# A ring of seven places for the turned blocks, own banks for the last unit, and transposes of the identity at the start

### Which function is being tuned?

```python
def layer(h, bias, Wq, Wk, Wv, bv, Wo, bo):     # bias: 2 * adj in layer 0, adj in layer 1
    q, k, v = heads(h @ Wq.T), heads(h @ Wk.T), heads(h @ Wv.T + bv)
    scores = einsum("bhqd,bhkd->bhqk", q, k) * 384 ** -0.5 + bias
    scores = where(any(scores != 0, axis=-1, keepdims=True), scores, -inf)
    p = nan_to_num(softmax(scores, axis=-1))
    return einsum("bhqk,bkhd->bqhd", p, v).reshape(b, n, 384) @ Wo.T + bo
h = relu(layernorm(x)); x = x + layer(h, 2 * adj, *weights_0)
h = relu(layernorm(x)); x = x + layer(h, adj, *weights_1)
```

### What was edited?

`blocks` gets two more places, seven pairs in all: even units use places 0 to 4, odd units 5, 6, 2, 3 and 4. So the first two pairs wait for the transfers of the unit two back, and the third pair for those of the unit before. Room comes from layer 1's value weights, which take the place of layer 0's key weights. The last unit's transposed heads go to other memory; only its tenth head still waits for the transfers of the unit before. Its heads are turned in another order, the later ones into banks of their own (the score banks, once read), and ScalarE copies eight of them, VectorE four. The output projection begins with the two products that need only the high part. Before the first rows and weights, TensorE transposes the identity 36 and then 12 times into a bank that nothing reads.

```diff
+FREED = 6
+FILLERS = (36, 12)
+LAST_ORDER = (0, 1, 2, 3, 4, 5, 6, 11, 7, 8, 9, 10)
+SCALAR_COPIES = (0, 2, 4, 6, 8, 9, 10, 11)
...
-        own_weights = [(0, n) for n in "qkvo"] + [(1, n) for n in "qkv"]
+        own_weights = [(0, n) for n in "qkvo"] + [(1, n) for n in "qk"]
         w_high = {(l, n): sb(f"w_high_{l}{n}", [P, CH, H], F32R) for l, n in own_weights}
         w_low = {(l, n): sb(f"w_low_{l}{n}", [P, CH, H], F32R) for l, n in own_weights}
+        w_high[1, "v"], w_low[1, "v"] = w_high[0, "k"], w_low[0, "k"]
...
-        blocks = sb("blocks", [P, QUADS, MOVED * TILES * TILES * HEAD])
+        PLACE = PAIR * TILES * TILES * HEAD
+        FREE_PLACES = 2
+        blocks = sb("blocks", [P, QUADS, (MOVED // PAIR + FREE_PLACES) * PLACE])
...
+        def place_of(u, pair):
+            return pair if u.k % 2 == 0 or pair >= FREE_PLACES else pair + MOVED // PAIR
+        def first_place(u):
+            return FREE_PLACES if u.k % 2 else 0
...
-            return blocks[:, :, :].rearrange("p a b -> p (a b)")[:, head * TILES * N:(head + 1) * TILES * N]
+            if head < QUADS:
+                return blocks[:, head, MOVED // PAIR * PLACE:(MOVED // PAIR + FREE_PLACES) * PLACE]
+            if head < QUADS + 2:
+                return late_staging[:, (head - QUADS) * TILES * N:(head - QUADS + 1) * TILES * N]
+            if head < QUADS + 5:
+                return bias[head - QUADS - 2][:, :, :].rearrange("p a b -> p (a b)")
+            return blocks[:, 0, 0:TILES * N]
+        def copied_last(n):
+            by = int(n not in SCALAR_COPIES)
+            return by, sum(int(m not in SCALAR_COPIES) == by for m in range(n + 1))
+        def wait_copied_last(engine, n):
+            by, count = copied_last(n)
+            engine.wait_ge(last_copied[by], count)
+        def bank_of_share(u, part):
+            if u.k == LAST:
+                return score_bank[3] if part else score_bank[1]
+            return misc_bank[BANK_OF["share"][part]]
+        def heads_of(u, part):
+            if u.k == LAST and part:
+                return score_bank[2][:, 0:N]
+            return values_bank[:, 0:(2 - part) * N]
+        def bank_of_last(n):
+            if n <= FREED:
+                return score_bank[0] if n == FREED else misc_bank[BANK_OF["last"][n % 2]]
+            return misc_bank[1] if n == FREED + 1 else score_bank[(n - FREED - 1) % GROUP]
...
+                if u.k == 0:
+                    sync.wait_ge(pool_low_done, 2)
+                places = slice(first_place(u) * PLACE, (first_place(u) + MOVED // PAIR) * PLACE)
...
-                                       blocks[of * HEAD:(of + 1) * HEAD, to, :]
+                                       blocks[of * HEAD:(of + 1) * HEAD, to, places]
...
-                    if name == "o":
+                    if name in "vo":
...
+            def copy_last(u, n):
+                if u.k < LAST or copied_last(n)[0] == 1:
+                    return
+                act.wait_ge(last_turned, n + 1)
+                if LAST_ORDER[n] == MOVED - 1:
                     wait_moved(act, u.before(1))
-                else:
+                if LAST_ORDER[n] >= MOVED:
                     act.wait_ge(heads_ready, u.before(1).count(PARTS, PARTS))
-                nc.scalar.activation(probT_of(step), misc_bank[BANK_OF["last"][step % 2]][:, :], ACT.Copy
+                nc.scalar.activation(probT_of(LAST_ORDER[n]), bank_of_last(n)[:, :], ACT.Copy
...
-                (exps, 7, 11), (copy_last, 7, 6), (copy_last, 7, 8), (copy_share, 7, 0), (copy_last, 7, 10),
-                (heads_high, 7, 0), (copy_share, 7, 1), (heads_high, 7, 1),
+                (exps, 7, 11), (copy_last, 7, 6), (copy_last, 7, 8), (copy_last, 7, 9), (copy_last, 7, 10), (copy_last, 7, 11), (copy_share, 7, 0),
+                (copy_share, 7, 1), (heads_high, 7, 0), (heads_high, 7, 1),
...
-                    if u.k > 0:
-                        wait_moved(dve, u.before(1))
-                    else:
-                        dve.wait_ge(pool_low_done, 2)
-                n = PAIR * TILES * TILES * HEAD
+                    if u.k > 1:
+                        wait_moved(dve, u.before(2))
+                    if u.k == 0:
+                        dve.wait_ge(pool_low_done, 1)
+                if pair == FREE_PLACES and u.k > 0:
+                    wait_moved(dve, u.before(1))
+                place = place_of(u, pair) * PLACE
...
-                (negate_scores, 7, 11), (copy_last, 7, 5), (result, 6, 0), (copy_last, 7, 7), (copy_last, 7, 9),
-                (share_last, 7, 0), (result, 6, 1), (share_last, 7, 1), (scale_heads, 7, 0), (copy_last, 7, 11),
-                (heads_low, 7, 0), (scale_heads, 7, 1), (heads_low, 7, 1), (result, 7, 0), (result, 7, 1),
+                (negate_scores, 7, 11), (copy_last, 7, 5), (share_last, 7, 0), (copy_last, 7, 7), (share_last, 7, 1), (result, 6, 0), (scale_heads, 7, 0), (heads_low, 7, 0), (result, 6, 1),
+                (scale_heads, 7, 1), (heads_low, 7, 1), (result, 7, 0), (result, 7, 1),
...
+            def keep_clock(u, i):
+                if u.k > 0:
+                    return
+                if i == 0:
+                    pe.wait_ge(constants_done, 3)
+                for _ in range(FILLERS[i]):
+                    nc.tensor.transpose(values_bank[:, 0:P], identity[:, :], identity[:, :])
...
+                if n < FREED:
+                    use_bank(turn_last, u, n)
+                if n == FREED:
+                    pe.wait_ge(neg_done, u.count(2 * HEADS, 2 * HEADS))
+                if n == FREED + 1:
+                    wait_copied_last(pe, FREED - 1)
+                if n == FREED + 1 + GROUP:
+                    wait_copied_last(pe, FREED)
+                transpose_head(u, step, bank_of_last(n)).then_inc(last_turned, 1)
...
-                for k in range(CH)[part_groups(part)]:
-                    for n, (r, w) in enumerate(((headsT_low, high), (headsT_high, low), (headsT_high, high))):
-                        mm = nc.tensor.matmul(misc_bank[BANK_OF["out"][i]][:, 0:H], r[:, k, where], w[:, k, :],
-                                              start=(k == 0 and n == 0), stop=(k == CH - 1 and n == 2))
+                into = misc_bank[BANK_OF["out"][i]][:, 0:H]
+                groups = range(CH)[part_groups(part)]
+                for k in groups:
+                    for n, w in enumerate((low, high)):
+                        nc.tensor.matmul(into, headsT_high[:, k, where], w[:, k, :], start=(k == 0 and n == 0), stop=False)
+                pe.wait_ge(heads_split_done, u.count(PARTS, part + 1))
+                for k in groups:
+                    mm = nc.tensor.matmul(into, headsT_low[:, k, where], high[:, k, :], start=False, stop=(k == CH - 1))
...
+                (keep_clock, 0, 0), (transpose_rows, 0, 0), (transpose_rows, 0, 1), (keep_clock, 0, 1),
...
-                (turn_last, 7, 6), (turn_last, 7, 7), (turn_last, 7, 8), (turn_last, 7, 9), (turn_last, 7, 10),
-                (end_out, 6, 1), (weigh_values, 7, 0), (turn_last, 7, 11), (spread_share, 7, 0),
-                (spread_share, 7, 1), (weigh_values, 7, 1), (begin_out, 7, 0), (end_out, 7, 0), (begin_out, 7, 1),
+                (turn_last, 7, 6), (turn_last, 7, 7), (turn_last, 7, 8), (turn_last, 7, 9), (turn_last, 7, 10), (turn_last, 7, 11), (spread_share, 7, 0), (weigh_values, 7, 0), (spread_share, 7, 1), (end_out, 6, 1),
+                (weigh_values, 7, 1), (begin_out, 7, 0), (end_out, 7, 0), (begin_out, 7, 1),
```

More of the change, by code:

```diff
@@ L524, in _ @@
             for stage, k, i in (
-                (add_half, 7, 2), (add_half, 7, 3), (add_rest, 7, 1), (add_half, 7, 4), (heads_low, 6, 0),
-                (heads_low, 6, 1), (add_half, 7, 5), (add_output_bias, 7, 0), (add_rest, 7, 2),
+                (add_half, 7, 2), (add_half, 7, 3), (add_rest, 7, 1), (add_output_bias, 7, 0), (add_half, 7, 4),
+                (heads_low, 6, 0), (heads_low, 6, 1), (add_half, 7, 5), (add_rest, 7, 2),
             ):
@@ L570, in copy_share @@
                 nc.scalar.activation(sharesT[:, groups, :].rearrange("p a n -> p (a n)"),
-                                     misc_bank[BANK_OF["share"][part]][:, 0:(2 - part) * N], ACT.Copy
+                                     bank_of_share(u, part)[:, 0:(2 - part) * N], ACT.Copy
                                      ).then_inc(sharesT_copied, 1)
@@ L611, in copy_probT @@
                                      ).then_inc(probT_copied, 1)
-            def copy_last(u, step):
-                if u.k < LAST or step % 2:
+            def copy_last(u, n):
+                if u.k < LAST or copied_last(n)[0] == 1:
                     return
-                act.wait_ge(last_turned, step + 1)
-                if step < MOVED:
+                act.wait_ge(last_turned, n + 1)
+                if LAST_ORDER[n] == MOVED - 1:
                     wait_moved(act, u.before(1))
-                else:
+                if LAST_ORDER[n] >= MOVED:
```

(65 more changed lines are left out.)

### What does the profiler show before the change?

The page is one execution under the profiler, slowest core; times in us unless marked ns, Lnnn a source line. Parts: engine busy times, 40 slices in busy tenths (PEclk is TensorE's granted clock), DMA queues, the critical chain, the costliest instruction groups (busy, mean ns, idle before and its releaser), DMA issues.

```text
span 232.6 us, 5592 instructions; the slowest of 8 cores (227.3 to 232.6 us)
## 1 busy us (share of the span) xinstructions
PE 195.3 (84%) x1712; PEld 160.9 (69%) x1712; DVE 181.4 (78%) x583; ACT 171.1 (74%) x526; POOL 170.3 (73%) x177
## 2 busy tenths in 40 slices
PE   0396996699899989988999899998999886399865
PEld 0295895696688678876789578876886675267644
DVE  2447699988999699959997899969986998155642
ACT  2716689988899898988888886898798859536240
POOL 1109989879799997998799978896888498608500
PEclk9999798599999999999999999999999999679979
DMA  5998402997389546965489229920993068900101
GB/s 143 250 291 236 109 2 47 228 248 181 103 198 249 125 124 148 256 154 135 100 221 224 50 50 243 238 61 20 237 243 93 3 147 249 281 7 0 49 22 68
DMA packets 18590, 33.93 MB, mean 146 GB/s; under 512 B 3200, under 2 KB 13184, under 8 KB 18560
## 3 DMA queue, kind: packets, MB, share of 16 engines
q1 hardware_dynamic: 18560, 33.57, 55.7%
HBM read 8.13 MB, written 1.57 MB: 42 GB/s over the span
## 4 chain that ended last, share of the span: by engine, by line
PE 23%; DVE 20%; issue 19%; SPq 18%; ACT 10%; DMA 7%; POOL 2%; DVEq 0%; ACTq 0%; POOLq 0%
SPq L351 16%; PE misc_bank L1115 8%; DVE neg L776 7%; DVE blocks L797 7%; DMA moved<-blocks 6%; ACT prob L597 5%; PE misc_bank L1158 5%; PE values_bank L1036 3%; PE misc_bank L1140 3%; DVE headsT L896 2%; PE misc_bank L1006 2%; SPq L305 1%; PE misc_bank L1088 1%; DMA rows<-x 1%; ACT qk L664 1%
## 5 line engine op out<-in xcount | busy, mean ns | idle before, releaser
L597 ACT ACTIVATE prob<-neg,guard 128x256 f32<-128x256 f32 x192 | 95.0, 499 | 3.2 <-DVE blocks L797 2.9
L433 POOL TENSOR_TENSOR half<-neg 128x512 f32<-128x512 f32 x48 | 61.3, 1287 | 14.8 <-DVE guard L776 13.4
L776 DVE CUSTOM_DVE_ANT_0 neg<-score_bank,bias 128x256 f32<-128x256 f32 x192 | 70.1, 413 | 0.7 <-PE score_bank L977 0.5
L797 DVE STREAM_TRANSPOSE blocks<-prob 128x1024 f32<-128x1024 f32 x35 | 41.8, 1223 | 12.7 <-DMA moved<-blocks 12.7
L597 ACT ACTIVATION_READ_ACCUMULATOR prob<-neg,guard 128x1 f32 x192 | 36.6, 191 | 0.0
L442 POOL TENSOR_TENSOR half<-half 128x512 f32<-128x512 f32 x24 | 31.0, 1291 | 0.7
L977 PE MATMUL score_bank<-qk 32*128 32x256 f32 (+1 forms) x408 | 28.2, 315 | 3.2 <-DVE guard L776 3.2
L1036 PE MATMUL values_bank<-moved,values 128*32 128x256 f32 x280 | 22.6, 411 | 9.7 <-DMA moved<-blocks 6.0
L977 PEld LDWEIGHTS score_bank<-qk 32*128 32x128 f32 (+1 forms) x408 | 20.3, 186 | 10.7 <-DVE guard L776 4.5
L1036 PEld LDWEIGHTS values_bank<-moved,values 128*32 128x32 f32 x280 | 9.6, 116 | 18.2 <-DMA moved<-blocks 7.5
L470 POOL TENSOR_TENSOR headsT_low<-headsT,headsT_high 128x512 fp32r<-128x512 f32 (+1 forms) x14 | 14.2, 1017 | 10.3 <-ACT headsT_high L674 10.3
(11 more groups left out here) (106 smaller groups left out, 553.6 us busy)
## 6 DMA issues: line engine op xcount, KB each, us to landing
moved<-blocks SPq DMA_DIRECT2D x112, 160.0 KB, 3.2
qk<-qk SPq DMA_DIRECT2D x28, 128.0 KB, 2.4
qk<-qk SPq DMA_DIRECT2D x28, 64.0 KB, 2.1
rows<-x SPq DMA_DIRECT2D x4, 384.0 KB, 10.3
out<-rows SPq DMA_DIRECT2D x8, 192.0 KB, 2.5
bias<-adj SPq DMA_DIRECT2D x4, 256.0 KB, 11.1
late_staging<-w0q SPq DMA_DIRECT2D x3, 192.0 KB, 5.5
blocks<-w0v SPq DMA_DIRECT2D x1, 576.0 KB, 10.2
```

The source lines that it names most:

```text
L433: nc.gpsimd.tensor_tensor(half[:, step % GROUP:step % GROUP + PAIR, :, :], n[:, :, :, 0:N // 2], n[:, :, :, N // 2:N], ALU.add).then_inc(h ...
L597: nc.scalar.activation(prob[:, (u.k * HEADS + step) % PROB, q, :], neg[:, step % NEG, q, :], ACT.Exp, scale=-1.0, bias=guard[u.k % 2][:, g ...
L776: nc.vector.tensor_tensor_reduce(out=neg[:, step % NEG, q, :], in0=score_bank[step % GROUP][:, q * N:(q + 1) * N], in1=bias[u.t][:, q, :], ...
L797: nc.vector.transpose(blocks[:, :, pair * n:(pair + 1) * n].rearrange("p a (b i) -> p b a i", i=HEAD), prob[:, at:at + PAIR, :, :].rearran ...
```

### How fast was the old version?

| what | value |
|---|---|
| median of 3 runs | 233.23 us (231.96 to 234.85) |
| the profiled execution, its own time | 234.43 us |
| its span on the slowest core | 232.6 us |
| TensorE busy | 195.3 us (84%) |
| VectorE busy | 181.4 us (78%) |
| ScalarE busy | 171.1 us (74%) |
| GpSimd busy | 170.3 us (73%) |
| chain that ended last, share on SyncE's queue | 18% |
| chain that ended last, share on TensorE | 23% |
| chain that ended last, share on VectorE | 20% |

### What was predicted before the run?

The prediction took a loop from unit to unit, 24.5 us long, to bound the kernel, not one engine. From 233.2 us it took 7 for the units, 4 at the end and 0.5 at the start: 222 us, range 216 to 229.

### Did it help?

Faster: a run takes 4.9% less time than it did.

The changed kernel takes 221.28 us (median of 4 runs, 220.96 to 222.12); the kernel before, run beside it, takes 232.59. The ratio is 0.9507, with a 95% interval of 0.9411 to 0.9603. Times are medians of all runs, ratios compare fast runs alone, without those in which the cores of one die ran longer at a lower clock. The profiled execution took 220.96 us.

The account below looks back on a forecast made before the run.

Parts of the forecast that it names:

- The ring: In the units: the first two pairs and the work behind them run while the transfers are under way, 2.3 us less.
- a loop: Steady state, from one unit's first transfer to the next one's: 24.5 us, said to bound the kernel instead of one engine.
- The loop's gain: In the six units that wait for the one before: 1.2 us less each, 7 us in all.
- Its cap: In the units: busy engines don't give all 2.3 us; TensorE's work is 22.7 us of a unit, VectorE's 21.9.
- the shorter loop: In a unit: landing, weighing on TensorE, scaling and turning the rest, 22.2 us, which is 2.3 us less.
- The end: Last unit: copies and exponentials no longer wait for the landing; with own banks and earlier high products, 4 us less.
- the high products first: Output projection at the end: earlier high products, counted with the last unit's own banks in a 4 us gain.
- The start: Before the first rows and weights: identity transposes run while TensorE has nothing to do, gaining 0 to 1 us.
- The rival: TensorE or its clock takes the freed time back: 0.3 us a unit, about 230 us; chance 0.18 within 2%.
- The sum: Whole kernel: 233.2 - 7 - 4 - 0.5, about 222 us.

### Why the prediction came out as it did

**Main cause, foretold.** The kernel fell from 232.6 to 221.3 us because the first two pairs of a unit no longer wait for the transfers of the unit before. The ring of seven places, put alone into the old kernel, took it to 223.65 us. With the first pair of each unit waiting again for the unit before, and all else of the change kept, the new kernel took 230.11 us. The prediction said that a unit is held by a loop (turn the pairs, 13.8 us until the transfers are issued and landed, turn the first two pairs, scale, turn the rest) and that the ring takes the 2.58 us wait and the work behind it out of the loop. VectorE's wait before it turns a pair went from 12.7 us in all to 0.0.

**The loop's gain, mis-sized.** The prediction took 1.2 us for each of six units, 7 us; it was 1.4 us, 8.5 us in all (145.5 to 137.0 us from the first set of transfers to the last, by the medians of the eight cores). Its cap, that the engines would not let all 2.3 us of the shorter loop come, was right in kind: about 0.9 us did not. It read the cap from TensorE's busy time, 22.7 us of a unit, and then stayed 0.6 us above it; the measured unit, 22.8 us, lies almost on it. What holds there is not TensorE alone, though. With 1.05 us taken from TensorE's work in each unit, the last two of the six units were 0.39 and 0.65 us shorter, but the third and fourth were not (22.71 to 22.99 and 23.02 to 22.93); with 0.78 us taken from VectorE's, a unit was 0.14 us shorter in the mean. GpSimd, which the cap left out, is busy 22.3 of 23.0 us in the fourth unit, as long as either; it was not relieved, so its part stays open.

**The end.** The prediction foretold 4 us; the stage from the last set of transfers to the end fell by 3.8 us (43.0 to 39.2), and TensorE's idle time in it, on the slowest core, by 4.1, its busy time being the same. But one of the reasons given, the high products first, is worth nothing: with the old order of products the end takes 38.9 us. With the ring alone in the old kernel it takes 42.0, in the new kernel with the first pair waiting for the unit before again 40.3, so about 1 us of it is the ring's. The rest came with the last unit's banks, its copies, its order of heads and the order of the last work on GpSimd, where the output bias is added earlier, together. The waits of VectorE and ScalarE before their copies, for the transfers of the unit before, are gone: 5.5 and 2.5 us in the kernel before (first fence), where the waits of the last stretch of the kernel after (second fence) name those transfers only before TensorE's weighing.

```profile
DVE blocks L869 <- DMA moved<-blocks: 5.5, 1, 5.5
...
ACT blocks L625 <- DMA moved<-blocks: 2.5, 1, 2.5
```

```profile
ACT blocks L683 <- PE misc_bank L1075: 4.7, 1, 4.7
...
PE values_bank L1117 <- DMA moved<-blocks: 1.6, 1, 1.6
```

Which of these did how much was not tried. That the end came to the foretold 4 us, with one of its two reasons worth nothing, is in part luck.

**The start, missed.** The prediction gave the transposes of the identity 0 to 1 us and put 0.5 into its sum. Without them the kernel took 220.65 us, so they gave nothing and perhaps cost 0.6. The step that failed is that TensorE's speed matters there: its first projections start 0.12 us apart instead of 0.21, and then it waits for rows whose normalisation has hardly moved (it starts at 20.9 us with the transposes, at 21.0 without).

**The rival.** That TensorE or its clock takes the freed time back, leaving 0.3 us a unit, did not happen: a unit gained 1.4 us, and the granted clock in the units was 1.00 before and after.

**The sum.** The forecast of 222 us lies 0.7 us from the measured 221.3, in part by luck: the units gave 1.5 us more than foretold, and the start gave nothing where 0.5 us was foretold and was 0.9 us longer in the profiled executions.

### What carries over to other kernels?

A buffer with one place for each piece can hold up its writer until slow transfers have read it. A few places more let the writer go on: here two beside the five gave 9 us, of the 12.7 us that the writer had waited. Before counting the wait as gain, look for the next loop and for what the engines can take: both could be read from the profile before, and the gain ended where TensorE was busy 96 to 99% of a unit. After that, judge each stage by itself: a microsecond taken from TensorE in every unit bought 0.4 to 0.6 us in the two units where it was 99% busy and GpSimd had room (82 to 91%), and nothing in the two where VectorE and GpSimd were 97% busy as well.

### What did the runs show of the hardware that was not expected?

With the transposes of the identity, TensorE's clock was lower later on. The mean granted clock between 20 and 30 us was 0.66 to 0.83 on five of eight cores with them; without them, and in the kernel before, which has none, it was 0.83 on one and 1.00 on seven, in the profiled execution of each. What the engine did before was to finish its projections sooner and then wait longer for the second unit's rows (2.89 us against 1.66 in the traces of the two slowest cores). Of the 24 cores of these three executions, the seven with the lower clock are all among the eight that waited longest there. But the eighth, which waited 2.93 us, kept 1.00 there. The speed won in one stage was lost in the next; that the longer wait is what lowered the clock is argued, no run separates the two. The Trainium skill, in "TensorE: Matmul & The Clock Gate", section "What's actually happening", says that the engine starts at half its clock and falls back to it when idle. This case's trace agrees in the main: 256 columns start 0.21 us apart in a cold start, 0.12 us after 48 transposes; and after the wait of 2.89 us the granted clock is 0.50, the level of 1.2 GHz, from 23 to 27 us, where 384 columns start 0.32 us apart, against 0.175 at 1.00. For the cold start the spacing alone shows it, as the granted clock of the profile reads 1.00 from 10 to 15 us in both kernels.

Of the 13.8 us until a unit's sixteen transfers have landed, in the kernel before, SyncE's queue takes 10.7 us to issue them, one after the other, about 0.6 us each (10.1 and 10.9 us in the two sets shown of the kernel after); the last lands some 3 us later. The Trainium skill, in "DMA: Bandwidth & Descriptors", section "Issuing engines are not separate DMA queues", calls the time to initiate one DMA usually small beside the DMA itself. For one transfer the trace agrees, 0.6 us against 3.1 from issue to landing; sixteen in a row on one queue make it the larger part.
